# One-hots of eight segments per instruction, node index outermost, in the count stage of a graph network

## The chip, the cores and the metric

One core of a Trainium2 chip runs the whole program in one launch. The metric is the device time of one execution in microseconds (us), taken as the median of the runs shown.

## The reference, cut to what matters

A graph of 3125 nodes (128 features) and 100,000 edges, sorted by their target node `dst`, goes through four graph layers. Targets are drawn as `3125 * u**2`, so low node numbers have many edges and high ones few; sources `src` are uniform. Several of the layers only need a sum over edges of a row that depends on the far node:

```python
agg = jax.ops.segment_sum(x[src], dst, num_segments=n)          # layer 3, three times
deg = jax.ops.segment_sum(jnp.ones((src.shape[0],), x.dtype), dst, num_segments=n)
h_neigh = agg / jnp.maximum(deg, 1.0)[:, None]
# layer 1: the same sum in the other direction
msg = (Xn @ msg_w + msg_b)[dst]
agg = jax.ops.segment_sum(msg, src, num_segments=n)
```

Such a sum is a product with the 3125 x 3125 matrix that counts the edges between each pair of nodes. The kernel makes that matrix once, in both orientations, and uses it four times.

## The kernel before

Nodes lie in 25 blocks of 128 (`NB`), so the count matrix has 625 tiles of 128 x 128, called slots (`NBK`). The program is a sequence of stages; each has one program per engine, and a barrier of all engines separates a stage from the next, so a stage lasts as long as its slowest engine.

- *Rank stage*: a counting sort of the edges. GpSimd scatters edge rows into `rows_by_dst` with indirect DMAs of 128 edges.
- *Attention stage*: layer 0. Beside its own work, GpSimd sends part of a second list, `ids_by_src`, with `IdScatter`: 782 columns of 128 edges, each one indirect DMA (L275), with a wait on two semaphores in turn every 8 columns. The list is needed only after the count stage, and its columns are divided by hand over three stages: 0 to 360 in attention, 360 to 440 in the segment stage, 440 to 782 in the count stage.
- *Segment stage* (`segment_stage`): the sorted edges are columns of 128. A segment is the part of a column that belongs to one slot; there are at most `SEG` = 1408. For each segment the stage works out its slot, and per edge the local node of either end, where an edge outside the segment gets a value that matches no node. The slot number comes from comparisons of a running index with the 625 first segments, held as 25 rows by 25 columns (`start`): for each chunk of 512 segments, 25 steps of one `is_ge` on VectorE (L784) and two matmuls that add up over the 25 rows (L707, L708), then a tail of nine VectorE operations (L787 to L797). Matmuls with one-hots of columns (L803, L729) then spread the edges' keys into the tables `seg_src` and `seg_lo` (f32), and `seg_at`, `seg_free` (int32) hold each segment's place in PSUM and how many slots must have been freed.
- *Count stage* (`counts_stage`): for each segment VectorE makes two one-hots of 128 edges x 128 nodes (L853 for the source, L854 for the target) from `iota_h` and a key per edge, four segments per group in a ring of `Q` = 4 groups; the keys are copied out of the tables one ring ahead (L844, L845). TensorE loads the addresses of 16 segments and four `free` values into registers (L870, L871) and then runs two matmuls per segment (L881 and L883, one for each orientation) into 2 of the 16 slot places of PSUM (8 banks, a pair of slots in each). ScalarE waits until the last segment of a pair is in, copies the bank to `ct_out` (ring of 4, L895) and writes zeros over the bank (L897). SyncE stores each pair with three DMAs: one into `count_dst` (L918) and two into `count_src` (L922).

`ids_by_src` is read back behind the count stage (L1268). All further stages are untouched by the change.

Of the kernel before, what the change touches and what calls it, by code (L numbers as in the profile page):

```python
# [11 lines left out]
ds = bass.ds  # L12
# [26 lines left out]
SEG_LOOPS = SEG // STEP  # L39
# [614 lines left out]
def segment_stage(k, o, ids):  # L654
# [6 lines left out]
    chunks = [(x, min(512, SEG - x)) for x in range(0, SEG, 512)]  # L661
    tiles = [(x, min(P, J - x)) for x in range(0, J, P)]
    R = slice(0, NB)
    with ExitStack() as c:
# [3 lines left out]
        change = k.sb("sg_change", [P, NB], BF16, c)  # L668
        past = k.sb("sg_past", [NB, 4, 512], BF16, c)
# [12 lines left out]
        with k.block() as block:  # L682
            @block.sync
            def _(sp):
                sp.wait_ge(laid, 3)
                sp.dma_start(k.seg_ends[0:1, :].rearrange("a (d s) -> a d s", d=NB), whole[R, 3, :]).then_inc(flat, 16)
                sp.wait_ge(flat, 16)
# [8 lines left out]
            def _(pe):  # L696
# [4 lines left out]
                for x, (at, w) in enumerate(chunks):  # L701
                    if x >= 2:
                        pe.wait_ge(taken, x - 1)
                    for s in range(NB):
                        n = x * NB + s
                        pe.wait_ge(pasts, n + 1)
                        pe.matmul(pc[:, x % 2, 0, 0:w], k.ones_h[R, :], past[:, n % 4, 0:w], start=(s == 0), stop=(s == NB - 1))  # L707
                        mm = pe.matmul(pc[:, x % 2, 1, 0:w], change[R, s:s + 1].to_broadcast([NB, P]), past[:, n % 4, 0:w],  # L708
                                       start=(s == 0), stop=(s == NB - 1))
                        if s == 0:  # L710
                            mm = pe.matmul(pc[:, x % 2, 2, 0:w], k.ones_h[R, :], past[:, n % 4, 0:w], start=True, stop=True)
                        mm.then_inc(summed, 1)
# [21 lines left out]
            def _(act):  # L734
# [4 lines left out]
                for x, (at, w) in enumerate(chunks):  # L739
                    act.wait_ge(expanded, x + 1)  # L740
                    act.copy(k.seg_lo[:, at:at + w], px[:, 1, 0:w]).then_inc(out_a, 1)

            @block.vector
            def _(dve):
# [24 lines left out]
                link(dve.tensor_tensor(change[R, 0:1], val[R, 0:1], px[R, 0, 1:2], ALU.subtract))  # L769
# [8 lines left out]

                for x, (at, w) in enumerate(chunks):
                    for s in range(NB):  # L780
                        n = x * NB + s
                        if n >= 4:
                            dve.wait_ge(summed, n - 3)
                        dve.tensor_scalar(past[:, n % 4, 0:w], iota_seg[R, at:at + w], start[R, s:s + 1], None, ALU.is_ge  # L784
                                          ).then_inc(pasts, 1)
                    dve.wait_ge(summed, (x + 1) * NB)
# [5 lines left out]
                    groups = slice(at // G, (at + w) // G)  # L792
# [3 lines left out]
                    dve.tensor_scalar(k.seg_at[0:1, at:at + w], slot_i[:, 1, 0:w], 2 * P, None, ALU.mult)  # L796
                    dve.tensor_scalar(k.seg_free[0:1, groups], slot_i[:, 0, 0:w].rearrange("a (n g) -> a n g", g=G)[:, :, G - 1], 2, 2,  # L797
                                      ALU.mult, ALU.add)
# [9 lines left out]
                for x, (at, w) in enumerate(chunks):  # L808
# [3 lines left out]
                    dve.tensor_tensor(k.seg_src[:, at:at + w], px[:, 0, 0:w], negsb[:, at:at + w], ALU.add).then_inc(out_v, 1)  # L812


def counts_stage(k, by_block, by_far, ids):
# [3 lines left out]
    onehots, staged, accumulated, freed, kept, cleared = (k.sem("ct_" + s) for s in (  # L819
        "onehots", "staged", "accumulated", "freed", "kept", "cleared"))  # L820
    stored = [k.sem(f"ct_stored{p}") for p in range(Q)]
    pairs = -(-NBK // 2)
    with ExitStack() as c:
        src_hot = k.sb("ct_src_hot", [P, Q, G, P], BF16, c)
        src_key = k.sb("ct_src_key", [P, Q, G], F32, c)
        dst_key = k.sb("ct_dst_key", [P, Q, G], F32, c)
        dst_hot = k.sb("ct_dst_hot", [P, Q, G, P], BF16, c)
        zeros = k.sb("ct_zeros", [P, 512], F32, c)
        out = k.sb("ct_out", [P, Q, 2, 2, P], F32, c)
        slots = k.ps("ct_slots", [P, 8 * 512], c)  # L830
        with k.block() as block:
# [5 lines left out]
            def _(dve):  # L837
                dve.memset(zeros[:], 0.0).then_inc(cleared, 1)
                dve.memset(slots[:], 0.0).then_inc(freed, 16)

                def keys_of(n, s):
                    if not isinstance(n, int) or n >= Q:
                        dve.wait_ge(onehots, n - Q + 1)
                    dve.tensor_copy(src_key[:, s, :], k.seg_src[:, ds(n * G, G)])  # L844
                    dve.tensor_copy(dst_key[:, s, :], k.seg_lo[:, ds(n * G, G)]).then_inc(staged, 1)  # L845

                def body(i):
                    for p in range(Q):
                        for n, s, _ in group(i, p, loops=SEG_LOOPS):
                            reuse(dve, accumulated, n, Q, each=G)  # L850
                            dve.wait_ge(staged, n + 1)
# [4 lines left out]
                            if not isinstance(n, int) or n + Q < Q * SEG_LOOPS:  # L856
                                keys_of(n + Q, s)
                keys_of(0, 0), keys_of(1, 1), keys_of(2, 2), keys_of(3, 3)
                body(0)
                with dve.Fori(1, SEG_LOOPS - 1) as i:  # L860
                    body(i)
                body(SEG_LOOPS - 1)

            @block.tensor
            def _(pe):
                registers = [pe.alloc_register(f"at{n}") for n in range(Q * G)]
                until = [pe.alloc_register(f"until{n}") for n in range(Q)]
                bounded = [pe.alloc_register(f"bounded{n}") for n in range(Q)]
                with pe.Fori(0, SEG_LOOPS) as i:
                    pe.load(registers, k.seg_at[0:1, ds(i * Q * G, Q * G)])  # L870
                    pe.load(until, k.seg_free[0:1, ds(i * Q, Q)])  # L871
                    for reg, least in zip(until, bounded):
                        pe.reg_alu(least, reg, 2, ALU.max)
                    column = [pe.snap(reg, donate=True, min_val=0, max_val=15 * 2 * P) for reg in registers]
                    free = [pe.snap(reg, donate=True, min_val=2, max_val=NBK + 1) for reg in bounded]
                    for s in range(Q):
                        pe.wait_ge(onehots, i * Q + s + 1)
                        pe.wait_ge(freed, free[s])
                        for g in range(G):
                            at = column[s * G + g]  # L880
                            pe.matmul(slots[:, ds(at, P)], dst_hot[:, s, g, :], src_hot[:, s, g, :], start=False, stop=True,  # L881
                                      skip_group_check=True)
                            pe.matmul(slots[:, ds(at + P, P)], src_hot[:, s, g, :], dst_hot[:, s, g, :], start=False, stop=True,  # L883
# [948 lines left out]
def build(nc, a, out):  # L1832
    with ExitStack() as ctx:
# [22 lines left out]
        attention_stage(k, by_dst, sum0, even0, IdScatter(k, by_src, "ia", 0, 360))  # L1856
        far_ends_stage(k, by_dst)
        k.seg_src = k.sb("seg_src", [P, SEG], F32, segs)
        k.seg_lo = k.sb("seg_lo", [P, SEG], F32, segs)
# [155 lines left out]
```

## Time and profile before

| | us |
|---|---|
| median of 3 runs | 5984.74 (5984.13 to 5985.23) |
| profiled execution, its own time | 5980.49 |
| span of its records | 5978.7 |
| segment stage, barrier to barrier | 1743.5 to 1874.5 |
| count stage, barrier to barrier | 1874.5 to 2573 |

| engine | busy us | share of the span |
|---|---|---|
| TensorE (PE) | 4054.4 | 68% |
| TensorE weight loads (PEld) | 3339.3 | 56% |
| VectorE (DVE) | 3606.1 | 60% |
| GpSimd (POOL) | 3146.9 | 53% |
| ScalarE (ACT) | 1572.5 | 26% |

Stages run one after the other, so the shares of the whole span say little; a stage is read by a view cut to its stretch. Times in the profile count from the span's start. "Idle before" is the time for which an engine stood still ahead of a group's instructions, with what ended it; "issue" means that nothing the profile shows was waited for. Instructions of an engine overlap, so their durations may add up to more than the time between their starts. PEclk is the clock granted to TensorE, 1.00 being 2.4 GHz and 0.50 being 1.2 GHz.

### The profile page before, as it was taken

How to read it: one execution, taken by the hardware profiler on the slowest of the kernel's cores; microseconds unless marked ns; L12 is line 12 of the kernel's file. 1: busy time of each engine (PE TensorE's matmuls, PEld its weight loads, DVE VectorE, ACT ScalarE, POOL GpSimd, SP SyncE). 2: the span in 40 equal slices, each digit the busy share in tenths (PEclk: the TensorE clock that was granted, in tenths of full speed). 3: DMA queues.
4: the chain of work that ended last, by engine and by line, in shares of the span. 5: the costliest groups of instructions: out<-in, count | busy, mean ns of one | idle time of the engine just before them, and what ended most of it. 6: DMA issues, size and time to landing. Idle time of an engine off the chain costs nothing. (4 is left out here: it accounts for less than half of the span.)

```text
span 5978.7 us, 108483 instructions
## 1 busy us (share of the span) xinstructions
PE 4054.4 (68%) x27840; PEld 3339.3 (56%) x27841; DVE 3606.1 (60%) x11532; ACT 1572.5 (26%) x4579; POOL 3146.9 (53%) x3236
## 2 busy tenths in 40 slices
PE   4333333299987556538577777764899999949775
PEld 3222222299963444434466666664788888835333
DVE  7444444388886888866677777775544444450123
ACT  2000000299950356620111111111233333310000
POOL 1777777677426773000277777750677777710000
PEclk9955555599976555559788888876999999979888
DMA  7121111322200245517122222240223233336643
GB/s 226 53 54 54 52 54 52 67 54 52 52 26 15 78 120 146 159 41 264 54 77 76 77 77 77 77 61 11 73 77 77 76 77 77 76 43 246 241 177 141
DMA packets 597905, 536.15 MB, mean 90 GB/s; under 512 B 315474, under 2 KB 531278, under 8 KB 584990
## 3 DMA queue, kind: packets, MB, share of 16 engines
q1 hardware_dynamic: 481182, 370.32, 20.6%
q0 software_dynamic: 116608, 164.52, 10.8%
q8 instruction: 45, 0.74, 0.0%
q14 instruction: 70, 0.57, 0.0%
HBM read 389.07 MB, written 145.43 MB: 89 GB/s over the span
## 5 line engine op out<-in xcount | busy, mean ns | idle before, releaser
L1283 POOL DMA_INDIRECT es_rows<-table_kv,es_far x832 | 813.6, 978 | 876.2 <-ACT es_far L1277 648.0
L1283 POOL DMA_INDIRECT ms_rows<-table_a,ms_far x832 | 812.6, 977 | 457.4 <-ACT ms_far L1277 235.4
L275 POOL DMA_INDIRECT rows_by_dst<-rk_rows,at x782 | 757.5, 969 | 351.1 <-issue 237.8
L275 POOL DMA_INDIRECT ids_by_src<-src_meta,at x782 | 760.6, 973 | 279.2 <-issue 246.3
L440 PE MATMUL rk_po<-rk_rhs,rk_oht 128*128 128x200 f32 x400 | 203.1, 615 | 619.2 <-DVE rk_m L592 619.2
L881 PE MATMUL ct_slots<-ct_src_hot,ct_dst_hot 128*128 128x128 bf16 x1408 | 366.6, 285 | 283.3 <-issue 160.6
L440 PEld LDWEIGHTS rk_po<-rk_rhs,rk_oht 128*128 128x128 f32 x400 | 102.5, 317 | 642.0 <-DVE rk_m L592 524.0
L1040 PE MATMUL es_sums<-es_rows,es_woh 128*128 128x193 f32 x1664 | 425.3, 412 | 0.0
L1601 DVE TENSOR_SCALAR ms_oht<-ms_nodes,iota_col 128x512 bf16<-128x512 f32 x208 | 156.1, 751 | 380.1 <-PE ms_nodes L1047 378.3
L608 DVE TENSOR_TENSOR rk_weighed<-rk_rows,att_m 128x512 f32<-128x512 f32 x100 | 69.8, 698 | 520.1 <-DMA rk_rows<-in_edge_attr 520.1
L853 DVE TENSOR_SCALAR ct_src_hot<-iota_h,ct_src_key 128x128 bf16<-128x128 bf16 x1408 | 363.3, 263 | 32.2 <-PE ct_slots L883 22.1
L854 DVE TENSOR_SCALAR ct_dst_hot<-iota_h,ct_dst_key 128x128 bf16<-128x128 bf16 x1408 | 370.6, 267 | 0.0
L883 PE MATMUL ct_slots<-ct_dst_hot,ct_src_hot 128*128 128x128 bf16 x1408 | 366.5, 285 | 0.0
L1040 PEld LDWEIGHTS es_sums<-es_rows,es_woh 128*128 128x128 f32 x1664 | 364.1, 246 | 0.6 <-issue 0.6
L881 PEld LDWEIGHTS ct_slots<-ct_src_hot,ct_dst_hot 128*128 128x128 bf16 x1408 | 146.4, 104 | 368.5 <-issue 347.4
L1375 PE MATMUL es_lane<-ident,es_below 128*128 128x128 f32 x416 | 118.3, 373 | 305.9 <-DVE es_below L1458 305.8
L1562 PE MATMUL ms_phid<-ms_ft,w1c 128*128 128x128 f32 x1664 | 323.7, 276 | 0.0
L1563 PE MATMUL ms_phid<-ident,ms_rows 128*128 128x128 f32 x1664 | 323.5, 276 | 0.0
L1141 PE MATMUL at_score<-ident,at_rows 128*128 128x128 f32 x1664 | 301.7, 303 | 0.0
L953 PE MATMUL sg_gs_sums<-sg_gs_rows,A 128*128 128x512 f32 (+1 forms) x700 | 274.4, 555 | 32.5 <-DMA sg_gs_rows<-count_src 32.5
L1564 PE MATMUL ms_phid<-ms_oht,b_parts 128*128 128x256 bf16 x1248 | 243.5, 276 | 74.0 <-DMA ms_rows<-table_a,ms_far 70.8
L1113 ACT ACTIVATE at_square<-iota_row,at_rows 128x128 bf16<-128x128 f32 x832 | 265.1, 389 | 85.0 <-DMA at_rows<-rows_by_dst 83.2
(463 smaller groups left out, 10285.3 us busy)
## 6 DMA issues: line engine op xcount, KB each, us to landing
sg_gs_rows<-count_src SPq DMA_DIRECT2D x75, 1600.0 KB, 6.2
count_src<-ct_out SPq DMA_DIRECT2D x625, 64.0 KB
gs_rows<-count_dst SPq DMA_DIRECT2D x25, 1600.0 KB, 6.1
count_dst<-ct_out SPq DMA_DIRECT2D x312, 128.0 KB
rows_by_dst<-blank_row SPq DMA_DIRECT2D x1, 28288.0 KB
at_rows<-rows_by_dst SPq DMA_DIRECT2D x208, 136.0 KB
ms_feat<-rows_by_dst SPq DMA_DIRECT2D x208, 128.0 KB
rk_rows<-in_edge_attr SPq DMA_DIRECT2D x390, 64.0 KB
```

The source lines that it names most:

```text
L275: pool.indirect_dma_start(table, bass.IndirectOffsetOnAxis(ap=at[0:lanes, place:place + 1], axis=0), rows[0:lanes], None).then_inc(sent, 16)
L440: pe.matmul(both, oht[:, s, g, :], rhs[:, s % 2, g].rearrange("p t q s -> p (t q s)"), start=True, stop=False)
L853: dve.tensor_scalar(src_hot[:, s, g, :], k.iota_h[:], src_key[:, s, g:g + 1], None, ALU.is_equal)
L854: ins = dve.tensor_scalar(dst_hot[:, s, g, :], k.iota_h[:], dst_key[:, s, g:g + 1], None, ALU.is_equal)
L881: pe.matmul(slots[:, ds(at, P)], dst_hot[:, s, g, :], src_hot[:, s, g, :], start=False, stop=True, skip_group_check=True)
L883: pe.matmul(slots[:, ds(at + P, P)], src_hot[:, s, g, :], dst_hot[:, s, g, :], start=False, stop=True, skip_group_check=True).then_inc(acc ...
L953: mm = pe.matmul(sums[:, h:h + w], x[:, b, 0:D], rows[:, b % 3, h:h + w], start=(b == 0), stop=(b == NB - 1))
L1040: mm = pe.matmul(sums(g // 2), oh(g), rows(g), start=(g % 2 == 0), stop=(g % 2 == 1))
L1141: mm = pe.matmul(tile, rows[:, s, g, SCORE:SCORE + 1].to_broadcast([P, P]), k.ident[:], start=False, stop=True)
L1283: pool.indirect_dma_start(rows[:, s, g, 0:table.shape[1]], None, table, bass.IndirectOffsetOnAxis(ap=far[:, s, g:g + 1], axis=0)).then_inc ...
L1562: pe.matmul(tile, k.w1c[:, t, :], ft[:, s, q, :], start=False, stop=False)
L1563: pe.matmul(tile, rows[:, s, 2 * q + t, :], k.ident[:], start=False, stop=False)
```

## The change

The change does the following.

- The tables of the segment stage hold 1416 segments, and chunks are 480 wide. The keys of both ends go into one table `seg_key` in bf16, interleaved; addresses and `free` values go into one table `seg_words` of 27 words per turn.
- The 625 first segments and the jumps of the tile number are written to DRAM and read back as 125 rows by 5 columns, so that a chunk has 5 steps of comparison and two matmuls, and one more step for the third sum.
- In the count stage a one-hot instruction makes both ends of eight segments at once: a tensor_tensor comparison of a table `nodes` (each node number 16 times) with the 16 keys of an edge row, repeated over the 128 nodes. Its output has the node outermost and the 16 one-hots innermost, so each matmul operand is read with a step of 16 elements. The ring has `CQ` = 3 groups of `GC` = 8 segments; TensorE's loop turns 59 times with one register load of 27, where it turned 88 times with two loads.
- The columns of `IdScatter` are divided 0 to 480, 480 to 545 and 545 to 782.

```diff
-SEG = 1408
+SEG = 1416
+GC = 8
+CQ = 3
+SEG_LOOPS = SEG // (CQ * GC)
+WORDS = CQ * GC + CQ
...
 def segment_stage(k, o, ids, flat_dram):
-    chunks = [(x, min(512, SEG - x)) for x in range(0, SEG, 512)]
+    chunks = [(x, min(SW, SEG - x)) for x in range(0, SEG, SW)]
+    F = 5
+    RF = slice(0, NBK // F)
...
-                sp.wait_ge(laid, 3)
+                sp.wait_ge(laid, 4)
+                sp.dma_start(flat_dram[0:1, :].rearrange("a (d s) -> (a d) s", d=NB), start[R]).then_inc(reloaded, 16)
+                sp.dma_start(flat_dram[1:2, :].rearrange("a (d s) -> (a d) s", d=NB), change[R]).then_inc(reloaded, 16)
+                sp.wait_ge(reloaded, 32)
+                sp.dma_start(spread_out[:], flat_dram.rearrange("t (p j) -> p t j", j=F)).then_inc(reloaded, 16)
                 sp.dma_start(k.seg_ends[0:1, :].rearrange("a (d s) -> a d s", d=NB), whole[R, 3, :]).then_inc(flat, 16)
...
-                    for s in range(NB):
+                    for j in range(F + 1):
...
+                        if j < F:
+                            pe.matmul(pc[:, x % 2, 0, 0:w], k.ones_h[RF, :], past[:, n % 4, 0:w], start=(j == 0), stop=(j == F - 1))
+                            mm = pe.matmul(pc[:, x % 2, 1, 0:w], change_h[:, j:j + 1].to_broadcast([NBK // F, P]), past[:, n % 4, 0:w],
+                                           start=(j == 0), stop=(j == F - 1))
+                        else:
+                            mm = pe.matmul(pc[:, x % 2, 2, 0:w], k.ones_h[R, :], past[R, n % 4, 0:w], start=True, stop=True)
...
-                    act.copy(k.seg_lo[:, at:at + w], px[:, 1, 0:w]).then_inc(out_a, 1)
+                    act.copy(k.seg_key[:, at:at + w, 1], px[:, 1, 0:w]).then_inc(out_a, 1)
...
+                dve.wait_ge(reloaded, 48)
+                dve.tensor_copy(change_h[:], spread_out[:, 1, :]).then_inc(shaped, 1)
+                dve.wait_ge(shaped, 1)
...
 def counts_stage(k, by_block, by_far, ids):
-        src_hot = k.sb("ct_src_hot", [P, Q, G, P], BF16, c)
-        src_key = k.sb("ct_src_key", [P, Q, G], F32, c)
-        dst_key = k.sb("ct_dst_key", [P, Q, G], F32, c)
-        dst_hot = k.sb("ct_dst_hot", [P, Q, G, P], BF16, c)
+        hot = k.sb("ct_hot", [P, CQ, P, GC, 2], BF16, c)
+        nodes = k.sb("ct_nodes", [P, P, 2 * GC], BF16, c)
...
+        def one_hot(s, g, side):
+            return hot[:, s, :, g, side]
...
+                dve.tensor_copy(nodes[:], wide(k.iota_h[:], 2 * GC, [P, P, 2 * GC])).then_inc(spread, 1)
+                dve.wait_ge(spread, 1)
                 dve.memset(slots[:], 0.0).then_inc(freed, 16)
...
-                            for g in range(G):
-                                dve.tensor_scalar(src_hot[:, s, g, :], k.iota_h[:], src_key[:, s, g:g + 1], None, ALU.is_equal)
-                                ins = dve.tensor_scalar(dst_hot[:, s, g, :], k.iota_h[:], dst_key[:, s, g:g + 1], None, ALU.is_equal)
-                            ins.then_inc(onehots, 1)
+                            dve.tensor_tensor(hot[:, s].rearrange("p e g t -> p e (g t)"), nodes[:],
+                                              over_blocks(k.seg_key[:, ds(n * GC, GC), :].rearrange("p g t -> p (g t)"), [P, P, 2 * GC]),
+                                              ALU.is_equal).then_inc(onehots, 1)
...
-                    pe.load(registers, k.seg_at[0:1, ds(i * Q * G, Q * G)])
-                    pe.load(until, k.seg_free[0:1, ds(i * Q, Q)])
+                    pe.load(words, k.seg_words[0:1, ds(i * WORDS, WORDS)])
...
-                    for s in range(Q):
-                        pe.wait_ge(onehots, i * Q + s + 1)
+                    for s in range(CQ):
+                        pe.wait_ge(onehots, i * CQ + s + 1)
                         pe.wait_ge(freed, free[s])
-                        for g in range(G):
-                            at = column[s * G + g]
-                            pe.matmul(slots[:, ds(at, P)], dst_hot[:, s, g, :], src_hot[:, s, g, :], start=False, stop=True,
-                                      skip_group_check=True)
+                        for g in range(GC):
+                            at = column[s * GC + g]
+                            src_hot, dst_hot = one_hot(s, g, 0), one_hot(s, g, 1)
+                            pe.matmul(slots[:, ds(at, P)], dst_hot, src_hot, start=False, stop=True, skip_group_check=True)
...
-        attention_stage(k, by_dst, sum0, even0, IdScatter(k, by_src, "ia", 0, 360))
+        attention_stage(k, by_dst, sum0, even0, IdScatter(k, by_src, "ia", 0, 480))
...
-        segment_stage(k, by_dst, IdScatter(k, by_src, "ic", 360, 440))
-        counts_stage(k, count_dst, count_src, IdScatter(k, by_src, "id", 440, FULL + 1))
+        flat_dram = nc.dram_tensor("seg_flat", (2, NBK), F32).ap()
+        segment_stage(k, by_dst, IdScatter(k, by_src, "ic", 480, 545), flat_dram)
+        counts_stage(k, count_dst, count_src, IdScatter(k, by_src, "id", 545, FULL + 1))
```

The rows below also use two other stages. In the rank stage L420 multiplies a stepped 128 x 128 operand (step 200 elements) by a moving operand of 4 x 25 columns (steps 200 and 800 elements), and L458 is a transpose: its weights are that first stepped operand and its moving operand is the contiguous identity. In the message stage (L1047, L1564) and the edge-sum stage TensorE's loops load block numbers into registers at L1022.

## Rows read from the trace of the kernel before

**Rows 1.** Busy time by stage: the stretch, its length, each engine's.

```profile
core 0: us, PE busy (x) PEld busy (x) DVE busy (x) ACT busy (x) POOL busy (x), PEclk, DMA share, GB/s
...
1122.00:1743.00 621.00, 562.04 (x4992) 544.85 (x4992) 519.85 (x2308) 535.05 (x2081) 344.81 (x360) 0.95 0.23 56
1743.50:1874.50 131.00, 104.37 (x255) 40.69 (x255) 64.36 (x156) 4.25 (x10) 87.87 (x81) 0.63 0.02 1
1874.50:2573.00 698.50, 411.94 (x2816) 292.96 (x2816) 604.74 (x3522) 357.90 (x626) 329.18 (x342) 0.50 0.43 118
```

**Rows 2.** Groups of the count stage: busy us, mean ns, idle before.

```profile
L881 PE MATMUL ct_slots<-ct_src_hot,ct_dst_hot 128*128 128x128 bf16 x1408 | 366.6, 285 | 283.3 <-issue 160.6 <-DVE ct_dst_hot L854 75.0 <-ACT ct_slots L897 40.4
...
L853 DVE TENSOR_SCALAR ct_src_hot<-iota_h,ct_src_key 128x128 bf16<-128x128 bf16 x1408 | 363.3, 263 | 32.2 <-PE ct_slots L883 22.1 <-DVE ct_dst_key L845 0.8
...
L895 ACT COPY ct_out<-ct_slots 128x512 f32<-128x512 f32 x313 | 182.7, 584 | 310.1 <-PE ct_slots L883 295.3 <-issue 14.5
```

**Rows 3.** Weight loads in order of time, from one turn to the next.

```profile
2005.95 0.11 PEld L883 LDWEIGHTS ct_slots<-ct_dst_hot,ct_src_hot 128*128 128x128 bf16 x1
2008.62 0.10 PEld L881 LDWEIGHTS ct_slots<-ct_src_hot,ct_dst_hot 128*128 128x128 bf16 x1 [2.56 <-issue]
...
2008.74 0.10 PEld L883 LDWEIGHTS ct_slots<-ct_dst_hot,ct_src_hot 128*128 128x128 bf16 x1
```

**Rows 4.** Windows of L881 (one matmul per segment) in two stretches.

```profile
1875.00:2275.00 400.00, 208.38 (x800) 83.18 (x800) 0.50 0.34 90
2275.00:2573.00 298.00, 158.25 (x608) 63.23 (x608) 0.50 0.55 156
```

**Rows 5.** Windows of L895 (one copy per pair of slots), same stretches.

```profile
1875.00:2275.00 400.00, 80.12 (x137) 0.50 0.34 90
2275.00:2573.00 298.00, 102.58 (x177) 0.50 0.55 156
```

**Rows 6.** SyncE's queue late in the stage, in order of time.

```profile
2480.91 0.43 SPq L918 DMA_DIRECT2D count_dst<-ct_out  x1
...
2482.54 0.43 SPq L918 DMA_DIRECT2D count_dst<-ct_out  x1
```

**Rows 7.** VectorE at the end of the attention stage.

```profile
1732.51 3.48 DVE L1243 TENSOR_TENSOR at_prod<-X,att_m 128x3200 f32<-128x3200 f32 x1
...
1740.27 0.18 DVE L1249 TENSOR_TENSOR at_own<-at_last_shift,at_own 128x25 f32<-128x25 f32 x1
```

**Rows 8.** TensorE in three stretches of the timeline: start, length, instruction, count.

```profile
35.74 6.61 PE L420 MATMUL rk_eq<-rk_ohs,rk_ohd 128*128 128x100 bf16 x37
...
503.30 0.44 PE L458 MATMUL rk_pt<-ident_h,rk_ohd 128*128 128x128 bf16 x2
...
1755.62 0.63 PE L707 MATMUL sg_pc<-sg_past,ones_h 25*128 25x512 bf16 x1
1756.04 0.63 PE L708 MATMUL sg_pc<-sg_past,sg_change 25*128 25x512 bf16 x1
```

**Rows 9.** Register loads by line: ns min/median/max, first and last start.

```profile
L870 PEldq TENSOR_LOAD <-seg_at x88: 1102/1268/1614, 1875.5 to 2561.6; - x88
...
L871 PEldq TENSOR_LOAD <-seg_free x88: 329/360/561, 1877.0 to 2563.2; - x88
...
L1022 PEldq TENSOR_LOAD <-src_block_i x27: 344/1597/1607, 2939.8 to 3999.2; - x27
...
L1022 PEldq TENSOR_LOAD <-dst_block_i x1: 592/592/592, 4809.4 to 4809.4; - x1
```

**Rows 10.** TensorE in the message stage, the next turn's first matmuls.

```profile
4810.64 0.39 PE L1047 MATMUL ms_nodes<-ident_h,dst_lo_h 128*128 128x128 bf16 x4
```

**Rows 11.** VectorE in the segment stage: the tail of a chunk.

```profile
1774.63 0.69 DVE L787 TENSOR_SCALAR sg_part<-sg_pc 128x512 f32<-128x512 f32 x1 [2.91 <-PE sg_pc L708]
...
1779.02 1.26 DVE L784 TENSOR_SCALAR sg_past<-sg_iota,sg_grid 25x512 bf16<-25x512 f32 x3
```

**Rows 12.** GpSimd's id scatters, grouped, in attention and in the segment stage.

```profile
L275 POOL DMA_INDIRECT ids_by_src<-src_meta,at x360 | 344.8, 958 | 127.1 <-issue 113.8 <-POOLq L77 12.2 <-DMA ids_by_src<-src_meta,at 1.0
...
L275 POOL DMA_INDIRECT ids_by_src<-src_meta,at x80 | 86.6, 1082 | 24.2 <-issue 24.2
```

More of the change, by code:

```diff
@@ L651, in tmp_tiles, with segment_stage @@
     return mask[:].rearrange("p s i -> p (s i)")[:, 0:J]
[L654 removed]
+def segment_stage(k, o, ids, flat_dram):
     nc = k.nc
@@ L703, in _ @@
                         pe.wait_ge(taken, x - 1)
-                    for s in range(NB):
-                        n = x * NB + s
+                    for j in range(F + 1):
+                        n = x * (F + 1) + j
                         pe.wait_ge(pasts, n + 1)
[L707 to L711, printed above, removed]
+                        if j < F:
[4 more added lines that the diff above has]
+                            mm = pe.matmul(pc[:, x % 2, 2, 0:w], k.ones_h[R, :], past[R, n % 4, 0:w], start=True, stop=True)
                         mm.then_inc(summed, 1)
@@ L811, in _ @@
                         hots_of(x + 2)
[L812 removed]
+                    dve.tensor_tensor(k.seg_key[:, at:at + w, 0], px[:, 0, 0:w], negsb[:, at:at + w], ALU.add).then_inc(out_v, 1)
 def counts_stage(k, by_block, by_far, ids):
     nc = k.nc
[L819 to L820 removed]
+    onehots, accumulated, freed, kept, cleared, spread = (k.sem("ct_" + s) for s in (
+        "onehots", "accumulated", "freed", "kept", "cleared", "spread"))
     stored = [k.sem(f"ct_stored{p}") for p in range(Q)]
@@ L858, in _ @@
-                keys_of(0, 0), keys_of(1, 1), keys_of(2, 2), keys_of(3, 3)
+                def body(i):
+                    for p in range(CQ):
+                        for n, s, _ in group(i, p, loops=SEG_LOOPS, ring=CQ):
+                            reuse(dve, accumulated, n, CQ, each=GC)
+                            dve.tensor_tensor(hot[:, s].rearrange("p e g t -> p e (g t)"), nodes[:],
+                                              over_blocks(k.seg_key[:, ds(n * GC, GC), :].rearrange("p g t -> p (g t)"), [P, P, 2 * GC]),
+                                              ALU.is_equal).then_inc(onehots, 1)
@@ L859, in _ @@
                 body(0)
-                with dve.Fori(1, SEG_LOOPS - 1) as i:
+                with dve.Fori(1, SEG_LOOPS) as i:
                     body(i)
-                body(SEG_LOOPS - 1)
             @block.tensor
             def _(pe):
-                registers = [pe.alloc_register(f"at{n}") for n in range(Q * G)]
-                until = [pe.alloc_register(f"until{n}") for n in range(Q)]
-                bounded = [pe.alloc_register(f"bounded{n}") for n in range(Q)]
+                words = [pe.alloc_register(f"word{n}") for n in range(WORDS)]
@@ L869, in _ @@
+                bounded = [pe.alloc_register(f"bounded{s}") for s in range(CQ)]
                 with pe.Fori(0, SEG_LOOPS) as i:
-                    pe.load(registers, k.seg_at[0:1, ds(i * Q * G, Q * G)])
-                    pe.load(until, k.seg_free[0:1, ds(i * Q, Q)])
-                    for reg, least in zip(until, bounded):
+                    pe.load(words, k.seg_words[0:1, ds(i * WORDS, WORDS)])
+                    for reg, least in zip(words[CQ * GC:], bounded):
                         pe.reg_alu(least, reg, 2, ALU.max)
-                    column = [pe.snap(reg, donate=True, min_val=0, max_val=15 * 2 * P) for reg in registers]
+                    column = [pe.snap(reg, donate=True, min_val=0, max_val=15 * 2 * P) for reg in words[0:CQ * GC]]
```

47 lines of the change are left out of this document (19 added, 28 removed).

## The prediction, made before the changed kernel ran

> **What bounds the kernel now.** I read the busy shares by stage first, then the groups of the count stage, then single turns of its loop. [rows 1] give the three stages that the diff touches: attention (1122 to 1743 us), segment (1743.5 to 1874.5) and counts (1874.5 to 2573, 698 us). No engine is full in counts; VectorE comes nearest with 605 of 698 us. [rows 2] say why: for each of the 1408 segments VectorE makes two one-hots (L853, L854) and loses only 32 us to waits, while TensorE idles 283 us ahead of L881, 161 of them in its own issue, 75 for one-hots and 40 for ScalarE's emptied banks. One turn of the loop (16 segments) takes 698 / 88 = 7.8 us with start and end left out. VectorE sets that, and TensorE's sequencer is close behind: a matmul every 0.122 us, 32 of them 3.9 us, 2.67 us from the last weight load of a turn to the first of the next [rows 3], and about 0.22 us between groups of four, together some 7.2 us. So taking VectorE's load away alone gives little; the question is what TensorE's turn becomes, and what stands behind it.
>
> Behind it stands the SyncE queue. Segments per pair of slots fall as the stage goes on: 800 segments and 137 pairs in the first 400 us (5.8 each), 608 segments and 176 pairs after that (3.5 each; the view counts one copy at the border twice) [rows 4, 5]. Each pair costs SyncE one issue for count_dst and two for count_src: 2480.91 to 2482.54 in one case, and 1.5 us on the mean of the issues around it [rows 6]. ScalarE's two copies per bank are below that (0.58 + 0.59 us busy, starts 1.19 us apart). At the end of the stage 298 us / 176 = 1.69 us go to a pair, so only 0.2 us of each is left to gain there.
>
> **The change, part by part.**
>
> *One-hots.* Eight short instructions and two key copies per 4 segments become one tensor_tensor of 2048 elements per 8 segments. No row has it in 16 bits. The nearest is 3.48 us for 3200 elements in f32 (L1243) [rows 7], 2.23 us for 2048; the lower end is half of it. Three per turn of 24 segments are 3.3 to 6.7 us. I take 6.7, and even that lies beside TensorE's turn (below), so it costs nothing; without that cover it would be the 6.7.
>
> *TensorE's operands.* Both operands of each matmul now step 16 elements, 32 bytes. The rank stage has a matmul that reads both operands at steps (400 and 1600 bytes): L420, 100 columns, 37 of them in 6.61 us, so (6.61 - 0.35) / 36 = 0.174 us each, 1.74 ns per column [rows 8]. Contiguous 512 columns at the granted 0.50 (1.2 GHz) of the segment stage start 0.43 us apart, 0.83 ns per column. Which operand costs it? L458 loads stepped weights and streams a contiguous identity: two take 0.44 us with a last one of 0.31, so they start 0.125 us apart for 128 columns [rows 8]. Stepped weights are hidden; the stepped moving operand is what doubles. The profile puts L420 at a granted 1.00, but it shows L458 at the same 0.44 us at 104 us (1.00) and at 503 us (0.50), so I use the nanoseconds and not the clock. Both operands take turns as the moving one here, so every matmul pays. Bounds: 0.122 us (no penalty, the sequencer's pace) and 128 x 1.74 ns = 0.223 us. The row with stepped moving data is the nearer, and I take 0.223. 48 per turn are 10.7 us.
> The Trainium skill (Advanced Engine Details and Errata, SBUF Cachelines) says that SBUF is read in lines of 16 bytes, and that an access pattern which takes a different line at each access pays a penalty. By it a step of 32 bytes pays as the steps of 400 and 1600 do, and the trace's 1.74 against 0.83 ns agrees as far as its large steps go; were the rule not to hold at 32 bytes, the sum would be the first rival's, 5855.
>
> *The registers.* Two loads per turn, 1.27 us for 16 and 0.36 for 4 registers, become one of 27 [rows 9]. A straight line gives 0.076 us per register and 2.1 us; a load of 18 took 1.60 (L1022, src_block_i: 9 groups of 2), which is 0.2 above the line, and its slope from 16 on would give 3.1. I take 2.4. The hole between turns becomes 2.67 - 1.24 (this turn's load) - 0.49 (second load and its register step) + 2.4 = 3.34 us. Does the array stand still in it? In the message stage the sequencer begins a load of 0.59 us at 4809.4, and the first matmul of the next turn (L1047) starts at 4810.64 with no idle ahead of it [rows 9, 10]: where the array is the slower of the two, the sequencer runs ahead of it, there by at least 1.24 us. Here issue needs 47 x 0.122 + 2 x 0.22 = 6.2 us, and with the hole 9.5 us, against 10.7 us of streaming. It gains over 4 us by the end of a turn, so I take the hole as hidden and the turn as 10.7 us. Bounds: 10.7 and 10.7 + 3.34 = 14.0 us.
>
> *Counts, summed.* The stage opens with a spread of the node index over 2048 elements (1.1 to 2.2 us) ahead of the clearing of the banks, and the first one-hot is one long instruction; I put the first matmul at 8.5 us instead of 7.1. The first 800 segments are 33.3 turns x 10.7 = 357 us. The other 616 (8 more than before, from SEG) are 25.7 turns, 275 us; SyncE needs 176 x 1.5 = 264. The two are so close that they will wait on each other at times; waits for emptied banks now come once per 8 segments and hold all their matmuls. I add 8 us. With 4.8 us after the last matmul: 8.5 + 357 + 283 + 4.8 = 653 us, 45 less than 698.
>
> *Segment stage.* 75 steps of two matmuls become 15, and the spread goes from 25 to 125 rows. At 0.43 us each [rows 8] a chunk goes from 51 x 0.43 = 21.8 us to 11 x 0.40 = 4.4, plus about 0.5 us until the first. The tail on VectorE (1774.63 to 1779.02, 4.4 us [rows 11]) stays. That is 17 us less in each of two chunks and 11 in the narrower third, 45 in all. The round trip through DRAM is new: two stores issued by SyncE, a wait, a load, a wait. The one small store there takes 0.9 us to issue and 2.1 until its wait ends, so 5.5 us in all, of which the key work of VectorE (2.5 us, L771 to L776) covers nearly half: +3. The chain would be 42 us shorter. But GpSimd sends 65 ids in this stage, and 80 took 86.6 + 24.2 = 111 us, ten more than its pace elsewhere [rows 12]; 65 take 91 to 92 us from 1745.4, then some 2.3 us for the landing and 0.5 to 6 us for its drain. It ends at about 1841, where the rest is done at 1833. So GpSimd takes over as the last, and the stage gives back 33 us. The seg_ends store moves behind the round trip on SyncE and has the whole chunk work as cover. If GpSimd ran undisturbed, 40.
>
> *Attention stage.* GpSimd's 360 ids from 1122.9 (344.8 + 113.8 us of issue, 1.28 each [rows 12]) end at 1584 with the wait; 480 end at 1122.9 + 480 x 1.28 + 2 = 1739 plus its drain. The other engines are done at 1740.7, after VectorE's last operation at 1740.3 [rows 7]. The cover is just used up: between 0 and +4 us, I take +1.5. In counts 237 ids x 1.28 = 303 us lie well inside the stage.
>
> Sum against the profiled execution: 5980.5 - 45 - 33 + 1.5 = 5904. The median of the runs is 4.2 us above that execution, so 5908 us.
>
> **The rivals.**
> *No penalty at 32 bytes.* For it: the rows have only larger steps; and a higher clock could buy it back. Against: it would have to differ from the one stepped row there is. TensorE is then paced by its sequencer, 6.2 + 3.34 = 9.5 us per turn: 33.3 x 9.5 = 317, then SyncE's 264 + 6, with 8.5 and 4.8: 600 us, 98 less. Time 5855.
> *Slower: the hole is not hidden.* The stepped matmuls cost 0.223 us and the array also stands still through the register load, because waits for one-hots or banks stop the sequencer from getting ahead. A turn is 14.0 us, 59 turns 826, the stage 839, 141 more: 6094 us. For it: the count loop, unlike the message stage, has two waits every 16 matmuls. Against: one-hots are at least a group early by the sum above. It decides where a turn passes (698 + 31.5 - 13.3) / 59 = 12.1 us.
> *A part of it.* Banks and SyncE hold TensorE back more than 8 us, or half of the hole shows in each turn: 5925 to 5985.
> *The one-hot instruction as the bound* would need over 3.6 us for 2048 elements; nothing points there.
>
> **How the numbers follow.** Forecast 0.50 (own range 5885 to 5925), no penalty 0.25, a part of it 0.12, slower 0.13. A difference under 0.2% (12 us) can't be told from none. The part of it reaches 5972 to 5985 with about 0.03, which is the chance of the same. Faster 0.84, same 0.03, slower 0.13. The range goes from 5838, below the no-penalty case by the lower bound of the register load and an undisturbed GpSimd, to 5985.
>
> **What would show it.** L881's successor and its twin should start 0.22 us apart instead of 0.122, with the granted clock still at 0.50; TensorE almost without idle in the first half of counts; VectorE about half idle; the stage at 653 us. A start distance of 0.12 means the first rival. Idle of over 1.5 us per turn ahead of the first matmul means the slower one. SyncE's issues should follow each other without holes in the last third. The segment stage should end with GpSimd, near 98 us. The prediction fails if a step of 32 bytes costs other than a step of 400, or if the sequencer can't run ahead.

## The result, and the profile of the changed kernel

The changed kernel takes 6116.8 us (median of 4 runs, 6114.2 to 6122.1) against 5985.0 us before (5984.1 to 5987.3): a ratio of 1.0221, interval 1.0203 to 1.0238. It is 132 us slower where 77 us faster was forecast. The profiled execution has a span of 6115.2 us against 5978.7.

First the busy time by stage, columns as in [rows 1].

```profile
core 0: us, PE busy (x) PEld busy (x) DVE busy (x) ACT busy (x) POOL busy (x), PEclk, DMA share, GB/s
1122.00:1744.00 622.00, 566.39 (x4992) 548.84 (x4992) 517.92 (x2298) 535.05 (x2080) 458.44 (x479) 0.95 0.23 55
1744.30:1844.60 100.30, 56.04 (x135) 22.63 (x135) 37.19 (x100) 4.55 (x10) 72.91 (x66) 0.74 0.02 1
1844.60:2706.10 861.50, 686.00 (x2832) 417.99 (x2832) 221.62 (x180) 365.26 (x626) 243.16 (x237) 0.50 0.33 96
```

Against [rows 1] the attention stage ends 0.7 us later, the segment stage takes 100 us instead of 131, and the count stage 861.5 instead of 698.5. So -31 and +163; the remaining 4 us lie behind these stages, within what the runs differ. Everything that went wrong is in the count stage. Its groups, as in [rows 2]:

```profile
L890 PE MATMUL ct_slots<-ct_hot 128*128 128x128 bf16 x1416 | 598.1, 422 | 188.6 <-issue 164.6 <-DVE ct_hot L867 24.0
...
L867 DVE TENSOR_TENSOR ct_hot<-ct_nodes,seg_key 128x2048 bf16<-128x2048 bf16 x177 | 216.7, 1225 | 619.7 <-PE ct_slots L891 619.7
...
L903 ACT COPY ct_out<-ct_slots 128x512 f32<-128x512 f32 x313 | 183.6, 587 | 481.9 <-PE ct_slots L891 477.5 <-issue 4.1
```

VectorE and ScalarE now wait for TensorE nearly all the time (620 and 478 us), and TensorE waits for nobody else: of its 189 us of idle time 165 are its own issue. The engine that sets the pace is TensorE with its sequencer. Next, its weight loads in order of time, in two places (as in [rows 3]): first within a turn, then across the end of the turn after it. The register load of the turn behind that end begins at 1915.3.

```profile
1906.01 0.15 PEld L890 LDWEIGHTS ct_slots<-ct_hot 128*128 128x128 bf16 x1
1906.26 0.15 PEld L891 LDWEIGHTS ct_slots<-ct_hot 128*128 128x128 bf16 x1
1906.49 0.14 PEld L890 LDWEIGHTS ct_slots<-ct_hot 128*128 128x128 bf16 x1
...
1918.44 0.15 PEld L890 LDWEIGHTS ct_slots<-ct_hot 128*128 128x128 bf16 x1
1918.68 0.15 PEld L891 LDWEIGHTS ct_slots<-ct_hot 128*128 128x128 bf16 x1
1922.54 0.15 PEld L890 LDWEIGHTS ct_slots<-ct_hot 128*128 128x128 bf16 x1 [3.71 <-issue]
1922.66 0.14 PEld L891 LDWEIGHTS ct_slots<-ct_hot 128*128 128x128 bf16 x1
```

Two things are to be read here. Matmuls start 0.24 us apart (0.2395 on the mean), where 0.223 was forecast and 0.122 was before. And TensorE still stands between turns, 3.7 us here. But not in every turn. The register loads of six turns in a row (ns min/median/max, then first and last start), the ones numbered 3 to 8 from 0:

```profile
L879 PEldq TENSOR_LOAD <-seg_words x1: 6436/6436/6436, 1889.4 to 1889.4; - x1
...
L879 PEldq TENSOR_LOAD <-seg_words x1: 2352/2352/2352, 1903.9 to 1903.9; - x1
...
L879 PEldq TENSOR_LOAD <-seg_words x1: 6807/6807/6807, 1915.3 to 1915.3; - x1
...
L879 PEldq TENSOR_LOAD <-seg_words x1: 6784/6784/6784, 1930.3 to 1930.3; - x1
...
L879 PEldq TENSOR_LOAD <-seg_words x1: 6803/6803/6803, 1945.2 to 1945.2; - x1
...
L879 PEldq TENSOR_LOAD <-seg_words x1: 2710/2710/2710, 1960.1 to 1960.1; - x1
...
L879 PEldq TENSOR_LOAD <-seg_words x59: 2352/7199/7961, 1844.7 to 2682.5; - x59
```

Loads 4 and 8 last 2.4 and 2.7 us, the three between them 6.8. After load 4 the next one starts 11.4 us later (1903.9 to 1915.3), after the others 14.9 to 15.0. The pattern holds to the end: 15 short loads, each number a multiple of four, and 44 long ones. A row of registers is 27 words of 4 bytes, so that load i begins 108 i bytes into the table, and only every fourth begins at a multiple of 16 bytes. From the first to the last matmul the loop takes 850 us: 2832 x 0.2395 = 678, and 44 times 3.9 us of standing still = 172. The sequencer is the same distance ahead each time: at the start of the load 15 matmuls of the turn before, 3.6 us, have still to start, in every turn but the last, after short loads and after long ones.

The segment stage went as forecast in its mechanism. VectorE and GpSimd at its end, and the end of attention (as [rows 7]), in order of time:

```profile
1740.55 0.18 DVE L1257 TENSOR_TENSOR at_own<-at_last_shift,at_own 128x25 f32<-128x25 f32 x1
...
1835.91 0.96 POOL L278 DMA_INDIRECT ids_by_src<-src_meta,at  x1 [0.30 <-issue]
1844.62 0.48 DVE L858 MEMSET ct_zeros<- 128x512 f32 x1 [16.05 <-PEq L80]
```

VectorE has been idle for 16 us when the count stage opens; GpSimd's last id went out at 1835.9. So GpSimd, with its drain, is the last, as the prediction said.

### The profile page after: what moved, and what is told of

The parts are those of the page before. It is cut to its first block and busy times, and to the rows that moved or that the text cites. A ratio compares the mean times of both kernels' runs of the same rounds, so it can differ in the third digit from the quotient of the medians.

```text
span 6115.2 us, 103110 instructions
## 1 busy us (share of the span) xinstructions
PE 4310.3 (70%) x27736; PEld 3470.9 (57%) x27737; DVE 3198.1 (52%) x8134; ACT 1580.8 (26%) x4579; POOL 3160.4 (52%) x3236
## 5 line engine op out<-in xcount | busy, mean ns | idle before, releaser
L278 POOL DMA_INDIRECT ids_by_src<-src_meta,at x782 | 775.1, 991 | 268.4 <-issue 246.7
L890 PE MATMUL ct_slots<-ct_hot 128*128 128x128 bf16 x1416 | 598.1, 422 | 188.6 <-issue 164.6
L891 PE MATMUL ct_slots<-ct_hot 128*128 128x128 bf16 x1416 | 595.0, 420 | 0.0
L867 DVE TENSOR_TENSOR ct_hot<-ct_nodes,seg_key 128x2048 bf16<-128x2048 bf16 x177 | 216.7, 1225 | 619.7 <-PE ct_slots L891 619.7
L890 PEld LDWEIGHTS ct_slots<-ct_hot 128*128 128x128 bf16 x1416 | 209.7, 148 | 332.9 <-issue 211.2
L903 ACT COPY ct_out<-ct_slots 128x512 f32<-128x512 f32 x313 | 183.6, 587 | 481.9 <-PE ct_slots L891 477.5
```

Source lines behind the costliest of these rows:

```text
L278: pool.indirect_dma_start(table, bass.IndirectOffsetOnAxis(ap=at[0:lanes, place:place + 1], axis=0), rows[0:lanes], None).then_inc(sent, 16)
L890: pe.matmul(slots[:, ds(at, P)], dst_hot, src_hot, start=False, stop=True, skip_group_check=True)
L891: pe.matmul(slots[:, ds(at + P, P)], src_hot, dst_hot, start=False, stop=True, skip_group_check=True).then_inc(accumulated, 1)
```

## The experiments

All times are medians beside runs of the kernel before on the same chip; "the changed kernel" is the one of the result above.

**Rows of 28 words.** What decides whether a register load takes 2.7 or 7 us?

```diff
+ROW = 28
-k.seg_words = k.sb("seg_words", [1, SEG_LOOPS * WORDS], I32, segs)
+k.seg_words = k.sb("seg_words", [1, SEG_LOOPS * ROW], I32, segs)
-pe.load(words, k.seg_words[0:1, ds(i * WORDS, WORDS)])
+pe.load(words, k.seg_words[0:1, ds(i * ROW, WORDS)])
```

> The changed kernel with one unused word behind the 27 of each turn, so that every register load begins at a multiple of 16 bytes. In the changed kernel the 27-register load lasted about 2.7 us and was hidden behind queued matmuls in every fourth turn (0, 4, 8, ...), where its first word lies at a multiple of 16 bytes, and about 7.3 us in the other three, with TensorE still for about 3.9 us more than in the hidden turns. Theory A (the start address decides): all turns take 48 x 0.2395 = 11.5 us, the 44 turns that stood still give back 172 us in all: 5945 us, 28 us faster... that is 40 us faster than before. Theory B (the address has nothing to do with it, three turns of four stand still for another reason): no change from the changed kernel, 6117 us. Theory C (any load longer than 64 bytes waits): all turns stand still, 6170 us.

Measured: 5951.2 us, ratio 0.9943 (0.9926 to 0.9960). The loads of this run:

```profile
L880 PEldq TENSOR_LOAD <-seg_words x59: 2340/2689/3177, 1848.2 to 2518.6; - x59
```

None is long any more; the loop takes 678 us, 172 less, and TensorE is not still between turns (once, for 1.7 us, ahead of the last). The sequencer again has 15 matmuls queued when a load begins. The time is 6 us above theory A's 5945. One unused word in 28 turned 2.2% slower into 0.6% faster. Theory A stands, B and C fall.

**Rows of 28 words, begun 4 bytes late.** The counter-test: the same rows, none of them at a multiple of 16 bytes.

```diff
-pe.load(words, k.seg_words[0:1, ds(i * ROW, WORDS)])
+pe.load(words, k.seg_words[0:1, ds(i * ROW + 1, WORDS)])
```

> The changed kernel (32-byte step) with rows of 28 words whose first word lies 4 bytes behind a multiple of 16, so that no load begins at one. If the start address decides, every load takes 7.3 us, every turn is about 15.4 us as the three of four were, and the time is 6116.8 + 14 x 3.9 = 6171 us. If rows of 112 bytes are what helped, whatever their start, 5951 us.

Measured: 6180.7 us (one run), 10 above the first theory's sum; the segment stage writes the table with the same offset. All loads are long:

```profile
L880 PEldq TENSOR_LOAD <-seg_words x59: 6433/7285/8018, 1848.6 to 2741.9; - x59
```

The start address decides, not the length of the row. The very first load (1848.6), with no matmul queued, already takes 6.57 us.

**Contiguous one-hots, 27 words.** Only the layout undone: does the 32-byte step cost what it seems to, and is the long load long by itself or because it waits for the queued matmuls?

```diff
-hot = k.sb("ct_hot", [P, CQ, P, GC, 2], BF16, c)
+hot = k.sb("ct_hot", [P, CQ, GC, 2, P], BF16, c)
-dve.tensor_tensor(hot[:, s].rearrange("p e g t -> p e (g t)"), nodes[:],
-                  over_blocks(k.seg_key[:, ds(n * GC, GC), :].rearrange("p g t -> p (g t)"), [P, P, 2 * GC]), ALU.is_equal)
+dve.tensor_tensor(hot[:, s].rearrange("p g t e -> p (g t) e"), over_blocks(k.iota_h[:], [P, 2 * GC, P]),
+                  wide(k.seg_key[:, ds(n * GC, GC), :].rearrange("p g t -> p (g t)"), P, [P, 2 * GC, P]), ALU.is_equal)
```

> The changed kernel with only the layout of the one-hots undone: the node index is innermost, both operands of each matmul are contiguous; one-hots are still made by one instruction per eight segments, 27 registers are still loaded at once. If the 32-byte step is what costs, matmuls start 0.122 us apart and a turn issues in 5.9 us; the sequencer then has nothing queued ahead. If a load at an uneven address only waits for the queue to empty, it costs 2.7 to 3.5 us of its own, a turn is about 9.7 us and the time about 5862 us. If such a load takes 7 us by itself whatever is queued, three turns of four are 13 us and the time about 6010 us. If the step is not what costs, matmuls stay 0.24 us apart and the time stays near 6117 us.

Measured: 6056.6 us, ratio 1.0122 (1.0105 to 1.0139). The weight loads across the end of one turn, and the register loads of two turns:

```profile
2204.55 0.10 PEld L887 LDWEIGHTS ct_slots<-ct_hot 128*128 128x128 bf16 x1
2204.67 0.10 PEld L888 LDWEIGHTS ct_slots<-ct_hot 128*128 128x128 bf16 x1
2213.45 0.10 PEld L887 LDWEIGHTS ct_slots<-ct_hot 128*128 128x128 bf16 x1 [8.67 <-issue]
```

```profile
L876 PEldq TENSOR_LOAD <-seg_words x1: 7888/7888/7888, 2205.2 to 2205.2; - x1
...
L876 PEldq TENSOR_LOAD <-seg_words x1: 2652/2652/2652, 2220.3 to 2220.3; - x1
```

Matmuls are back at 0.122 us. But the load at 2205.2 begins when the last matmul has started, has nothing to wait for, and lasts 7.9 us. So "it only waits for the queue" falls, and "7 us by itself" stands. The size given for it (6010) was 47 us low: three turns of four take 14.5 us and not 13, since about 1 us lies around the load. In the changed kernel the load at 1915.3 began 3.4 us ahead of the last weight load of its turn (1918.68), and these queued matmuls hid roughly half of it. Here they hide nothing, and the hole is 8.2 us on the mean of the long turns (8.7 in the one shown).

**Contiguous one-hots, rows of 28 words.** Both edits.

> Both edits together: contiguous one-hots and each register load at a multiple of 16 bytes. Matmuls 0.122 us apart, load 2.6 us: a turn of about 8.9 us, SyncE's queue (1.5 us per pair, 176 pairs) the bound in the last third: counts about 580 us, time about 5836 us. If the aligned load gains nothing where nothing is queued, 5862 us as in the run with 27 words.

Measured: 5867.4 us, ratio 0.9805 (0.9789 to 0.9821): 118 us faster than before, 31 less than expected. The load takes 2.8 us and the hole between turns 3.7, so a turn is 10.0 us and not 8.9 in the first two thirds, and 10.6 in the last.

**What step costs?** Rows of 28 words and one-hots in blocks of four, two or one segments (KB is 4, 2, 1), so that the node index steps 16, 8 or 4 bytes:

```diff
-hot = k.sb("ct_hot", [P, CQ, P, GC, 2], BF16, c)
+hot = k.sb("ct_hot", [P, CQ, GC // KB, P, KB, 2], BF16, c)
```

> Rows of 28 words, one-hots in blocks of four segments, so that the node index steps 8 elements, 16 bytes (32 in the changed kernel). If the price is one line of 16 bytes per column, it is full here too: matmuls 0.24 us apart, turn 11.5 us, 5951 us as with 28 words and 32 bytes. If the price grows with the distance, it is below: between 0.122 and 0.24 us, 5870 to 5950 us.

> The same in blocks of two segments: step 8 bytes, two columns in each 16 bytes. By lines of 16 bytes with two hits at full rate: matmuls 0.122 us apart and a turn of 10.1 us, 5867 us as with contiguous operands. If every step other than the next element costs: 0.24 us and 5951 us.

> The same with the blocks of one segment: step 4 bytes, four columns in each 16 bytes. By lines: 0.122 us apart, 5867 us. If every step costs: 0.24 us and 5951 us.

Measured, one run each: 5935.0, 5867.4 and 5863.2 us, on a chip on which the kernel before took 5973.6 us in its one run, 12 less than beside the runs above. Weight loads in order of time, first at 16 bytes, then at 8:

```profile
2002.73 0.15 PEld L894 LDWEIGHTS ct_slots<-ct_hot 128*128 128x128 bf16 x1
2002.96 0.15 PEld L895 LDWEIGHTS ct_slots<-ct_hot 128*128 128x128 bf16 x1
2003.20 0.14 PEld L894 LDWEIGHTS ct_slots<-ct_hot 128*128 128x128 bf16 x1
```

```profile
2002.37 0.11 PEld L895 LDWEIGHTS ct_slots<-ct_hot 128*128 128x128 bf16 x1
2002.49 0.11 PEld L894 LDWEIGHTS ct_slots<-ct_hot 128*128 128x128 bf16 x1
2002.61 0.11 PEld L895 LDWEIGHTS ct_slots<-ct_hot 128*128 128x128 bf16 x1
```

Matmuls start 0.234 us apart at 16 bytes and 0.122 at 8 and at 4; at 32 it was 0.239 to 0.2395. From 32 to 16 bytes the loop becomes 12.5 us shorter (677.8 and 665.4 us in the traces); the first time lies 16 us below 5951, and the rest of that is within what chips and runs differ. The price comes between 8 and 16 bytes and hardly grows behind that. At 8 bytes the matmul itself shows 293 ns where it has 285 at 4 bytes, which the sequencer's pace hides; a price at 8 bytes of less than that pace wouldn't show here.
The Trainium skill (Advanced Engine Details and Errata, SBUF Cachelines) wants at least two hits on each 16-byte line to take up the latency of the memory. By that a step of 8 bytes is free and one of 16 is not, and the trace agrees as far as the sequencer's pace lets it be seen: 0.122 and 0.234 us.

**Which operand?** Source one-hots contiguous, destination ones at 32 bytes.

```diff
-            return hot[:, s, :, g, side]
+            return hot[:, s, :, g, 1] if side else flat[:, s, g, :]
```

> Rows of 28 words; the source one-hots contiguous, the destination one-hots at the 32-byte step. The first matmul of a segment has stepped weights and a contiguous moving operand, the second the reverse. If the moving operand is what costs, as the prediction took it: about 0.12 us from the start of the first to the start of the second and 0.24 from there to the next first. If the stepped weight load costs, the reverse. If both must be contiguous, 0.24 and 0.24. Time between 5867 and 5951 us.

Measured: 5871.6 us (one run, on the chip of the three above). Matmuls in order of time; L894 has stepped weights and a contiguous moving operand, L895 the reverse:

```profile
2001.87 0.29 PE L894 MATMUL ct_slots<-ct_flat,ct_hot 128*128 128x128 bf16 x1
2001.95 0.42 PE L895 MATMUL ct_slots<-ct_hot,ct_flat 128*128 128x128 bf16 x1
2002.19 0.29 PE L894 MATMUL ct_slots<-ct_flat,ct_hot 128*128 128x128 bf16 x1
2002.27 0.41 PE L895 MATMUL ct_slots<-ct_hot,ct_flat 128*128 128x128 bf16 x1
```

A matmul with a contiguous moving operand is followed after 0.08 us, one with a stepped moving operand after 0.24. The pair takes 0.32 us, where two matmuls with both operands stepped took 0.48. The order of the starts alone doesn't settle which operand costs, although it was expected to: the stepped weights of the next L894 are loaded while L895 streams, so a slow weight load would put its 0.24 us in the same place. The weight loads ahead of the first two of these matmuls:

```profile
2001.64 0.17 PEld L894 LDWEIGHTS ct_slots<-ct_flat,ct_hot 128*128 128x128 bf16 x1
2001.87 0.12 PEld L895 LDWEIGHTS ct_slots<-ct_hot,ct_flat 128*128 128x128 bf16 x1
```

The stepped load is over at 2001.81, 0.06 us before its matmul starts, while the contiguous one is still running when its own does (2001.95). And L458, whose weights are all stepped and whose moving operand is contiguous, starts every 0.125 us [rows 8]. So the moving operand is what costs; this rests on the lengths of these records and on L458, not on the time of this run. The 0.08 was not expected. It is less than the 0.107 us that 128 contiguous columns take by [rows 8] (0.43 us for 512), so the two distances can't be taken as the prices of the two matmuls; what is safe to read is their sum.

**The segment stage alone.** The kernel before with the new segment stage and the split 480, 65, rest; the old count stage with its tables.

> The kernel before with only the segment stage of the change and its split of the id scatters (480, 65, rest); the count stage with its tables is the old one. The two traces show the stage at 131 us before and 100 us after: 31 us faster than before, 5954 us. If the wider spread only helped because of something the count stage changed, no difference.

Measured: 5959.4 us, ratio 0.9961 (0.9946 to 0.9975): 26 us faster. The two stages in its trace:

```profile
1743.60:1846.00 102.40, 57.65 (x135) 23.35 (x135) 38.65 (x103) 4.24 (x10) 73.35 (x66) 0.70 0.02 1
1846.00:2548.00 702.00, 412.01 (x2816) 293.00 (x2816) 599.25 (x3522) 358.10 (x626) 227.94 (x237) 0.50 0.42 117
```

28 to 29 us come from the segment stage, 3 are given back in counts. This part of the change is good by itself.

**All 28 words loaded.** The times so far suggest that a load at a multiple of 16 bytes takes its words four at a time.

```diff
-words = [pe.alloc_register(f"word{n}") for n in range(WORDS)]
+words = [pe.alloc_register(f"word{n}") for n in range(ROW)]
-pe.load(words, k.seg_words[0:1, ds(i * ROW, WORDS)])
+pe.load(words, k.seg_words[0:1, ds(i * ROW, ROW)])
```

> Contiguous one-hots, rows of 28 words, and all 28 words loaded (the spare one is a zero that nothing uses). 16 aligned words took 1.27 us (0.079 each), 27 take 2.8, and each word of a load from an uneven address 7.3 / 27 = 0.27 us. If aligned words are taken four at a time and only the last three of 27 one by one (24 x 0.079 + 3 x 0.27 = 2.7), 28 words take 28 x 0.079 = 2.2 us although they are more: the first two thirds of the turns go from 10.1 to 9.5 us, the last third stays at 10.3 to 10.5 (SyncE, 1.5 us per pair), time about 5850 us. If each aligned word costs 0.1 us, 28 take 2.9 us and the time is 5867 to 5873.

Measured: 5846.2 us, ratio 0.9769 (0.9753 to 0.9785). The load with 27 words (contiguous one-hots, rows of 28), then with all 28:

```profile
L877 PEldq TENSOR_LOAD <-seg_words x59: 2339/2816/3238, 1847.7 to 2442.6; - x59
```

```profile
L878 PEldq TENSOR_LOAD <-seg_words x59: 1877/2282/2566, 1845.9 to 2421.6; - x59
```

One word more takes 0.53 us less. A turn of the first two thirds takes 9.5 us instead of 10.0; the last third takes 10.6 per turn in both versions. In the last 14 turns (10.9 us each) SyncE's issues follow each other without a gap, 1.48 us per pair:

```profile
2340.11 0.43 SPq L925 DMA_DIRECT2D count_dst<-ct_out  x1
2340.59 0.95 SPq L929 DMA_DIRECT2D count_src<-ct_out  x2
2341.59 0.43 SPq L925 DMA_DIRECT2D count_dst<-ct_out  x1
2342.06 0.96 SPq L929 DMA_DIRECT2D count_src<-ct_out  x2
2343.07 0.43 SPq L925 DMA_DIRECT2D count_dst<-ct_out  x1
```

**A cheaper one-hot.** The contiguous layout makes the one-hot instruction longer (2.29 us instead of 1.22), and the group view says that TensorE waits for it.

> 28 words loaded from aligned rows as in the run before it, with the node index stepping 4 bytes (one segment per block), so that the one-hot instruction takes 1.22 us instead of the 2.29 us of the contiguous layout and the matmuls stay at 0.122 us. The trace of the contiguous version puts 181 us of TensorE's idle time, 55 times, down to the one-hots. If that is a real wait, turns of 9.5 us become shorter and the time falls by up to 30 us below 5846. If the register load ends at the same moment anyway, the time stays at 5846 within 6 us.

Measured: 5846.5 us, ratio 0.9767 (0.9751 to 0.9784), no difference. The group of matmuls and of one-hots, contiguous, then with a step of 4 bytes:

```profile
L866 DVE TENSOR_TENSOR ct_hot<-iota_h,seg_key 128x2048 bf16<-128x2048 bf16 x177 | 397.3, 2290 | 176.0 <-PE ct_slots L890 175.9
...
L889 PE MATMUL ct_slots<-ct_hot 128*128 128x128 bf16 x1416 | 356.1, 276 | 217.5 <-DVE ct_hot L866 180.8 <-ACT ct_slots L904 31.5
```

```profile
L895 PE MATMUL ct_slots<-ct_hot 128*128 128x128 bf16 x1416 | 356.6, 277 | 217.4 <-ACT ct_slots L910 95.9 <-issue 90.4 <-DVE ct_hot L870 25.9
...
L870 DVE TENSOR_TENSOR ct_hot<-ct_nodes,seg_key 128x2048 bf16<-128x2048 bf16 x177 | 216.7, 1225 | 355.3 <-PE ct_slots L896 355.3
```

TensorE is idle for 217 us in both; only the name of the releaser moved, from the one-hots to ScalarE and the issue. A register load of the second version, and the first weight load behind it:

```profile
L884 PEldq TENSOR_LOAD <-seg_words x1: 2485/2485/2485, 2037.8 to 2037.8; - x1
```

```profile
2040.70 0.10 PEld L895 LDWEIGHTS ct_slots<-ct_hot 128*128 128x128 bf16 x1 [3.27 <-issue]
```

The load ends at 2040.3, and the turn begins 0.4 us later. In both versions this distance is 0.39 to 0.44 us in every turn but the first and the last but one, so the register load ends last, and neither one-hots nor banks are waited for there. These two versions are the fastest here, 138 and 139 us below the kernel before and 270 below the changed one.

## Why the prediction was wrong, point by point

**The step that failed** is the register load, "I take 2.4", with what rests on it: "so I take the hole as hidden and the turn as 10.7 us". In 44 of 59 turns the load took about 7.3 us. The straight line of 0.076 us per register was drawn through two loads of 16 and 4 words whose rows lay 64 and 16 bytes apart, so that every one of them began at a multiple of 16 bytes [rows 9]. Rows of 27 words don't. In the 15 turns in which they do, the load took 2.7 us. The loop became 172 us longer by it, more than the whole loss.

**That the sequencer runs ahead** was right: in the turns with a short load TensorE was never still. But the lead isn't what a turn gains, as "It gains over 4 us by the end of a turn" has it: it was 15 matmuls, 3.6 us, in every turn, also where all loads were short. That is enough for a load of 2.7 us, not for one of 7.3: with the 0.4 us between the load's end and the next turn's first matmul, 7.3 + 0.4 - 3.6 = 4.1 us pass from one matmul's start to the next, 3.9 more than within a turn.

**The stepped operand**: the mechanism (the moving one pays, the weight load is hidden) is borne out by the records of the mixed run, the term was 7% too small, 0.2395 us instead of 0.223. 59 turns x 48 x 0.0165 us = 47 us.

**Counts, summed**: 653 us forecast, 861.5 measured. 172 for the load and 47 for the matmul make 219, less the 8 us of waits on SyncE, which didn't come because TensorE was slower than the queue: 211, against the 208.5 that were missing. The stage's start and end account for the other 2: 7.3 us to the first matmul and 4.1 after the last, where 8.5 and 4.8 were taken.

**One-hots**: they cost nothing, as said; the instruction took 1.22 us and not the 2.23 taken, near the lower bound.

**Segment stage**: -33 forecast, -31 measured in the changed kernel, GpSimd last. **Attention**: +1.5 forecast, +0.7 measured.

**The rivals**: the slower one, 14.0 us per turn and 6094 us, comes near the 14.4 and 6117 measured, but its mechanism is another. It had one-hots and banks stop the sequencer, and of 189 us of idle time only 24 are put down to the one-hots, all of them once at the start. "No penalty at 32 bytes" falls: the penalty is there, 0.12 us per matmul. Without the long loads the forecast's own case would have come to 5951 us, 43 above the 5908; and undoing the penalty as well gives 5867, near that rival's 5855.

## What to carry to other kernels

When a loop loads registers from a table, look where each row of the table begins: here one spare word per row was worth 166 us, and loading that spare word too another 21. When a straight line through two rows of a trace prices a third size, ask what the two have in common that the third has not. An engine whose sequencer is the bound shows its wait under whichever semaphore was passed last, and only an experiment that shortens the named work tells whether it was waited for.

## What the runs showed of the hardware that had not been expected

- TensorE's register load: 4 and 16 words at a multiple of 16 bytes took 0.36 and 1.27 us [rows 9], 28 words 2.28, which is 0.32 to 0.36 per four words. 27 words at a multiple of 16 took 2.7 to 2.8, as 6 x 0.32 + 3 x 0.27 = 2.7 would; from any other start 7.3, which is 27 x 0.27, alike at 4, 8 and 12 bytes past a multiple of 16 (7.3, 7.2 and 7.3 us). That four words travel together is worked out from these times, not seen. One load doesn't quite fit the sum: 18 words in the edge-sum stage, which by the program's index begin at a multiple of 16 bytes, took 1.60 us [rows 9], where it gives 1.8.
- The load grows through the stage, at an uneven start from 6.4 to 8.0 us. What it shares its way with was not tried.
- Matmuls with a moving operand of 128 columns, at a granted clock of 0.50, start 0.234 us apart at a step of 16 bytes and 0.2395 at 32, and 0.32 us per pair where every second one is contiguous. At 8 and 4 bytes they keep the 0.122 of contiguous ones.
- TensorE's sequencer had 15 matmuls queued when a register load began, in every turn but the last of the four versions in which both operands step 16 or 32 bytes, and none in the contiguous ones.
- The one-hot instruction over 2048 16-bit elements: 1.22 us where the keys are innermost, 2.29 where the key is broadcast along the innermost axis.
- GpSimd's id scatters took 1.03 us each in the count stage of the changed kernel, but 1.64 in the fastest version and 1.34 with its shorter one-hots. They stay off the path; the cause is open.
